# The first side's features loaded as whole rows, four row tiles to a buffer

**Profile.** How to read it: one execution, slowest core, us unless ns; L and a number is a source line. 1 busy time by engine, 2 the same in 40 slices (tenths; PEclk the granted TensorE clock), 3 DMA queues, 4 the chain that set the end, 5 groups by cost and what they waited for, 6 DMA issues and landing times.

```text
span 110.8 us, 1852 instructions
## 1 busy us (share of the span) xinstructions
PE 48.2 (44%) x842; PEld 31.6 (29%) x842; DVE 95.1 (86%) x61; ACT 13.3 (12%) x15; POOL 6.2 (6%) x9
## 2 busy tenths in 40 slices
PE   0097000000199950000079991000089985919960
PEld 0085000000056620000035550000045535909940
DVE  0269999999999968999999999999999999999931
ACT  4269992000000000000000000000000000000000
POOL 8900000000000000000000000000000002010000
PEclk9999999999999997555556999655558999997699
DMA  3999999999999999999999999999999999999200
GB/s 65 384 436 429 425 418 421 425 433 421 429 414 421 431 425 418 425 421 421 429 429 429 405 425 425 433 421 425 421 425 416 407 414 407 405 390 366 78 3 2
DMA packets 6583, 42.15 MB, mean 380 GB/s; under 512 B 784, under 2 KB 1808, under 8 KB 3120
## 3 DMA queue, kind: packets, MB, share of 16 engines
q1 hardware_dynamic: 6528, 41.95, 91.8%
q10 hardware_dynamic: 48, 0.10, 0.3%
HBM read 42.04 MB, written 0.00 MB: 379 GB/s over the span
## 4 chain that ended last, share of the span: by engine, by line
DMA 50%; SPq 17%; PE 17%; DVE 12%; issue 1%
DMA raw<-bfts 50%; SPq L177 16%; PE acc L306 16%; DVE raw L253 11%; SPq L181 1%; PE p_x L323 1%; PE p_x L348 0%; DVE mixed L269 0%; PE p_y L352 0%; DVE y_out L277 0%; DVE x L273 0%; DVE x L275 0%
## 5 line engine op out<-in xcount | busy, mean ns | idle before, releaser
L253 DVE STREAM_TRANSPOSE raw<-raw 128x2560 f32<-128x2560 f32 (+3 forms) x48 | 90.7, 1932 | 5.8 <-DMA raw<-bfts 3.8
L306 PE MATMUL acc<-raw,w_diag 128*32 128x256 f32 (+1 forms) x800 | 42.7, 377 | 53.4 <-DVE raw L253 53.4
L306 PEld LDWEIGHTS acc<-raw,w_diag 128*32 128x32 f32 x800 | 26.8, 123 | 68.8 <-DVE raw L253 32.6
L216 ACT COPY w_diag<-w_cols 32x640 f32<-32x640 f32 x8 | 10.4, 1350 | 1.2 <-DVE w_cols L231 1.1
L219 ACT COPY w_sums<-acc 128x256 f32<-128x256 f32 x1 | 0.4, 373 | 73.7 <-PE acc L306 73.7
L198 POOL TENSOR_TENSOR mixed<-w_sums,mix 128x256 f32<-128x256 f32 x1 | 0.7, 726 | 86.1 <-ACT w_sums L219 86.1
L226 DVE COPY to_all<-small 32x128 f32<-32x128 f32 x1 | 0.7, 749 | 4.9 <-DMA small<-params 4.9
L194 POOL MEMSET w_diag<- 128x5120 f32 x1 | 4.4, 4360 | 0.0
L284 PE MATMUL p_cols<-small,to_all 32*128 32x38 f32 x2 | 0.6, 402 | 5.8 <-DVE to_all L226 5.8
L284 PEld LDWEIGHTS p_cols<-small,to_all 32*128 32x128 f32 x2 | 0.5, 308 | 5.8 <-DMA small<-params 5.8
L297 PE MATMUL acc<-part_row,ftb_all 1*128 1x256 f32 x4 | 2.0, 664 | 0.0
(11 more groups left out here) (29 smaller groups left out, 10.1 us busy)
## 6 DMA issues: line engine op xcount, KB each, us to landing
raw<-wfts SPq DMA_DIRECT2D x16, 1280.0 KB, 20.6
raw<-bfts SPq DMA_DIRECT2D x11, 1280.0 KB, 31.6
raw<-bfts SPq DMA_DIRECT2D x6, 640.0 KB, 24.4
raw<-bfts SPq DMA_DIRECT2D x4, 320.0 KB, 17.2
raw<-bfts SPq DMA_DIRECT2D x8, 160.0 KB, 11.6
small<-params ACTq DMA_DIRECT2D x1, 92.8 KB, 4.2
out<-y_out SPq DMA_DIRECT2D x1, 4.0 KB, 1.4
```

The source lines that it names most:

```text
L216: nc.scalar.copy(diag[:, :, :, s], w_cols[:].rearrange("p b o c -> p c b o")).then_inc(w_ready, 1)
L253: return nc.vector.transpose(part, part)
L306: done = nc.tensor.matmul(acc[side][j * Q:(j + 1) * Q, tile * Q:(tile + tiles) * Q], w_diag[:, half * HALF_B + b].rearrange("p q s o -> p ...
```

**Old kernel.**

| | before |
|---|---|
| median of 3 runs | 112.84 us |
| the profiled execution's own time | 112.59 us |
| its span in the profile | 110.8 us |
| VectorE busy | 95.1 us (86%) |
| TensorE products busy | 48.2 us (44%) |
| bytes moved | 42.15 MB, mean 380 GB/s |
| GB/s in the 2.8 us slices from 5 us to 85 us | 405 to 436 |
| share of 16 DMA engines, SyncE's queue | 91.8% |
| wait of SyncE before the third unit's loads | 18.0 us |
| wait of SyncE before the last unit's loads | 18.7 us |

**Reference program.**

```python
# wfts, bfts: (1024, 5120) f32; stm: (1024, 1); ft_w: (4, 5120); ft_b: (4,)
w = einsum('bf,of->bo', wfts, ft_w) + ft_b          # first side
b = einsum('bf,of->bo', bfts, ft_w) + ft_b          # second side
acc = stm * concat([w, b], 1) + (1 - stm) * concat([b, w], 1)
l1_x = clip(acc, 0, 1)
l2_x = clip(l1_x @ l1_w.T + l1_b, 0, 1)
y = l2_x @ l2_w.T + l2_b                            # (1024, 1)
```

**Modification.** The first side is loaded in eight transfers of whole rows (20 KB for each partition, 2.56 MB each). The row tiles 0 to 3 go to the first buffer and 4 to 7 to the second. VectorE turns each of them in two instructions of 2560 features. TensorE multiplies one group of four tiles after the other, each over all 160 blocks in products of 128 columns. The second side stays as it was: its first half goes to the first buffer once group 0 is multiplied, and its second half, in the same pieces as before, to the second buffer once group 1 is multiplied.

```diff
+        rows = [x[:].rearrange("p (t h) f -> p t (h f)", h=2) for x in raw]
 ...
-            for unit in range(UNITS - 1):
-                side, half = unit % SIDES, unit // SIDES
-                for t in range(TILES):
-                    if unit >= SIDES and t == 0:
-                        sp.wait_ge(unit_done, unit - SIDES + 1)
-                    sp.dma_start(raw[side][:, t], feats[side][:, t, half * HALF_F:(half + 1) * HALF_F]).then_inc(
-                        loaded[unit * TILES + t], 16)
-            sp.wait_ge(unit_done, UNITS - SIDES)
+            for t in range(TILES):
+                sp.dma_start(rows[t // HALF_T][:, t % HALF_T], feats[0][:, t]).then_inc(row_loaded[t], 16)
+            sp.wait_ge(unit_done, 1)
+            for t in range(TILES):
+                sp.dma_start(raw[0][:, t], feats[1][:, t, 0:HALF_F]).then_inc(loaded[t], 16)
+            sp.wait_ge(unit_done, 2)
 ...
-            act.wait_ge(unit_done, 3)
+            act.wait_ge(unit_done, 2)
             nc.scalar.copy(w_sums[:], acc[0][:, 0:N]).then_inc(w_copied, 1)
 ...
+            for t in range(TILES):
+                dve.wait_ge(row_loaded[t], 16)
+                for half in range(2):
+                    part = rows[t // HALF_T][:, t % HALF_T, half * HALF_F:(half + 1) * HALF_F]
+                    nc.vector.transpose(part, part).then_inc(rows_turned, 1)
+            for t in range(TILES):
+                dve.wait_ge(loaded[t], 16)
 ...             (one turn for tiles 0 to 6, two half turns for tile 7, as before)
 ...
+            def multiply_rows(group, half):
+                for b in range(half * HALF_B, (half + 1) * HALF_B):
+                    j = b % NQ
+                    done = nc.tensor.matmul(
+                        acc[0][j * Q:(j + 1) * Q, group * HALF_T * Q:(group + 1) * HALF_T * Q],
+                        w_diag[:, b].rearrange("p q s o -> p (q s o)"),
+                        rows[group][:, :, b * Q:(b + 1) * Q],
+                        start=False, stop=b >= BLOCKS - NQ, skip_group_check=group > 0)
+                return done
 ...
-            for unit in range(UNITS - 1):
-                pe.wait_ge(tiles_turned, unit * TURNS + TILES)
-                multiply(unit, 0, HALF_B // 2)
-                pe.wait_ge(tiles_turned, (unit + 1) * TURNS)
-                multiply(unit, HALF_B // 2, HALF_B // 2, last=unit == UNITS - SIDES).then_inc(unit_done, 1)
+            for group in range(2):
+                pe.wait_ge(rows_turned, (group + 1) * TILES - 1)
+                multiply_rows(group, 0)
+                pe.wait_ge(rows_turned, (group + 1) * TILES)
+                multiply_rows(group, 1).then_inc(unit_done, 1)
+            pe.wait_ge(tiles_turned, TILES)
+            multiply(0, 0, HALF_B // 2)
+            pe.wait_ge(tiles_turned, TILES + 1)
+            multiply(0, HALF_B // 2, HALF_B // 2).then_inc(unit_done, 1)
```

More of the change, by code:

```diff
@@ L24 @@
 HALF_B = HALF_F // Q
+HALF_T = TILES // 2
 UNITS = SIDES * 2
-HALF_T = TILES // 2
 RANGES = ((0, 40), (40, 20), (60, 10), (70, 10))
@@ L117, in evaluate @@
         p_y = ps("p_y", [P, 512])
-        loaded = [sem(f"loaded{k}") for k in range((UNITS - 1) * TILES)]
+        row_loaded = [sem(f"row_loaded{t}") for t in range(TILES)]
+        loaded = [sem(f"loaded{t}") for t in range(TILES)]
         tail_loaded = [sem(f"tail_loaded{k}") for k in range(len(PIECES))]
@@ L131, in evaluate @@
         w_ready = sem("w_ready")
+        rows_turned = sem("rows_turned")
         tiles_turned = sem("tiles_turned")
@@ L153, in evaluate @@
         stored = sem("stored")
-        TURNS = TILES + 1
+        rows = [x[:].rearrange("p (t h) f -> p t (h f)", h=2) for x in raw]
         eye = small[:, S_EYE:S_EYE + Q]
@@ L253, in turn @@
                 return nc.vector.transpose(part, part)
-            for unit in range(UNITS - 1):
[L256 to L262, removed]
+            for t in range(TILES):
[5 more added lines that the diff above has]
+                dve.wait_ge(loaded[t], 16)
+                if t < TILES - 1:
+                    turn(0, 0, HALF_B, t).then_inc(tiles_turned, 1)
+                else:
+                    turn(0, 0, HALF_B // 2, t).then_inc(tiles_turned, 1)
+                    turn(0, HALF_B // 2, HALF_B // 2, t).then_inc(tiles_turned, 1)
             for i, piece in enumerate(PIECES):
@@ L300, in _, with multiply @@
                              start=True, stop=False)
-            def multiply(unit, first, blocks, tile=0, tiles=TILES, last=False, after=False):
-                side, half = unit % SIDES, unit // SIDES
+            def multiply_rows(group, half):
[7 more added lines that the diff above has]
+                return done
+            def multiply(half, first, blocks, tile=0, tiles=TILES, last=False, after=False):
                 for b in range(first, first + blocks):
@@ L306, in multiply @@
                     done = nc.tensor.matmul(
-                        acc[side][j * Q:(j + 1) * Q, tile * Q:(tile + tiles) * Q],
+                        acc[1][j * Q:(j + 1) * Q, tile * Q:(tile + tiles) * Q],
                         w_diag[:, half * HALF_B + b].rearrange("p q s o -> p (q s o)"),
-                        raw[side][:, tile:tile + tiles, b * Q:(b + 1) * Q],
+                        raw[half][:, tile:tile + tiles, b * Q:(b + 1) * Q],
                         start=False, stop=last and b >= first + blocks - NQ, skip_group_check=after)
@@ L339, in _ @@
                 pe.wait_ge(tail_turned, pieces)
-                last = multiply(UNITS - 1, *part, last=i in (FIRST_DONE, len(STEPS) - 1), after=i > FIRST_DONE)
+                last = multiply(1, *part, last=i in (FIRST_DONE, len(STEPS) - 1), after=i > FIRST_DONE)
                 if i == FIRST_DONE:
```

**Effect.** About level: a run takes 0.37% more time than it did.

The changed kernel took 113.18 us (median of 6, 113.00 to 113.31), the kernel before 112.70 us beside it (112.57 to 112.96): a ratio of 1.0037, 95% interval 1.0023 to 1.0052. It is slower by 0.4 to 0.5 us, where 112.4 us was forecast. The profiled execution took 113.08 us, with a span of 111.2 us.

What follows compares the result with a forecast made beforehand. Transfers and VectorE's turns together were taken to bound the kernel. 0.2 us lost by VectorE's backlog and about 0.6 us won by faster whole-row transfers gave 112.4 us, range 111.7 to 113.2 us.

Steps and rivals of the forecast that it cites:

- Transfers and turns bound this kernel together: Whole kernel: nearly all transfer until the last unit's third tile lands at 88.35 us, then VectorE turns without a pause.
- 20 KB gains 1 to 2% over 49 us, 0.5 to 0.9 us: First side's load: whole rows of 20 KB per partition have half the packets for 21 MB, gaining 0.5 to 0.9 us.
- Which brings all later landings forward: Transfers behind the first side's load: the 0.5 to 0.9 us gained by 20 KB rows makes every later landing earlier.
- the 0.6 us won in the sum: First side's load: about 0.6 us won by faster whole-row transfers, set against 0.2 us lost.
- 0.2 us behind the landing that sets the end: VectorE before its last stretch: backlog from whole-row tiles keeps it busy until 88.5 us, losing 0.2 us.
- TensorE stays off that path: Products: group 1 runs from near 57 to near 67 us, and the last loads still start in time.
- The way to the other side: Slower case: 20 KB rows move no faster, VectorE's backlog meets TensorE's half clock at the end: 113.2 us; slower had chance 0.14.

**Why the prediction was wrong.**

**Main cause.** The first transfer in whole rows (20 KB per partition) costs 0.9 to 1.0 us, more than the 0.5 to 0.6 us that the faster transfers behind it win. Shown by four kernels: with only the first row tile back in two transfers of 10 KB per partition, the kernel took 112.38 us, ratio to the kernel before 0.9955 (0.9938 to 0.9973); with only that tile in whole rows and the other seven in halves it took 113.86 us, ratio 1.0093 (1.0072 to 1.0113); with all eight in halves it equalled the kernel before, 1.0002 (0.9993 to 1.0010); the change itself stands at 1.0037. In the traces the first 2.6 MB had landed at 9.92 us before and at 10.55 us after, because one of the 16 DMA engines was 0.58 us behind the next. That engine never caught up: it was 1.06 us behind the first engine at the first row tile and 2.66 us behind it at the landing from which VectorE's last stretch starts, which is late by 0.42 us. The two profiles account for this: 0.6 us lost at the start and 0.4 us at about 40 us, less 0.6 us won by seven faster tiles.

**"Transfers and turns bound this kernel together."** Right: the kernel's end follows one landing, at 88.35 us before and 88.77 us after, with VectorE busy from there.

**"20 KB gains 1 to 2% over 49 us, 0.5 to 0.9 us."** Right in mechanism and size for the steady stream: a row tile came every 6.10 us instead of 6.17 to 6.18 us, 1.2%, and the seven tiles behind the first were worth 0.5 to 0.6 us in the runs.

**"Which brings all later landings forward."** This step failed, and with it the 0.6 us won in the sum. The prediction took a rate from the middle of the stream and applied it from the first byte, so it put the start at nothing; the start cost 0.9 to 1.0 us, and the later landings moved back. A part of that cost came only at 40 us, where an instruction fetch made one landing late: by 1.55 us in the change and 1.56 us with only the first tile whole, but by 1.26 and 1.27 us in the two runs with the first tile in halves, and by 1.19 us before. In the change the engine that was already last took the fetch: its lag behind the first engine went from 1.06 to 2.62 us, and the fifteenth engine stayed 0.5 us behind the first. With only the first tile whole it was so too, from 1.46 to 3.02 us. In the kernel before another engine took it: the former last, 0.46 us behind the first, stood fifteenth after it with 0.47 us. Why the fetch fell on the late engine in both kernels with a whole first tile is not shown.

**VectorE "0.2 us behind the landing that sets the end".** Wrong, by the 0.2 us that it put into the sum. VectorE had worked off its backlog by 82.4 us, and waited 0.18, 0.24 and 0.25 us for the first three tiles of the last unit. Two turns back to back took 5.57 us, not 5.67.

**"TensorE stays off that path."** Right, but not to the microsecond: the second group of four row tiles began at 57.7 us, not near 57, and ended at 71.6 us, not near 67, for the most part because TensorE stopped for 2.49 us within it. The transfers still had the second side's first half ahead of them, and the landings kept their 3.09 us from one to the next, so the last unit's loads lost nothing.

**The way to the other side.** It named 113.2 us. That the measured 113.18 us is so close is luck, since its reasons were others: rows that move no faster, VectorE's backlog, and TensorE's half clock at the end. The rows did move faster, VectorE had no backlog left when the landing that sets the end came, and the granted clock at 102 us was full.

**What to carry to other kernels.**

In this kernel, which streams without a gap, what the start cost was never won back. Where a kernel streams like that, try a first transfer of shorter rows, and long rows only behind it: here 10 KB in place of 20 KB for the first row tile turned a loss of 0.4% into a gain of 0.45%. Read a transfer by its last engine and not by the bytes per second, which hardly showed it (means of 380 and 379 GB/s). And a finer cut of the products brings more instruction fetches. It cost nothing where TensorE had time to spare, and 0.9 us of the profiled span where TensorE set the end.

**What the runs showed of the hardware.**

A small load on another queue came later too. VectorE's first instruction waits for the 93 KB of parameters; the kernel before, then the kernel after:

```profile
4.92 0.75 DVE L226 COPY to_all<-small 32x128 f32<-32x128 f32 x1 [4.92 <-DMA small<-params]
```

```profile
6.75 0.21 DVE L226 COPY to_all<-small 32x128 f32<-32x128 f32 x1 [6.75 <-DMA small<-params]
```

It came 1.8 us later beside 20 KB packets. With the first tile in halves it came at 4.80 and 4.93 us, with only the first whole at 7.08 us. The turning of features was not delayed by it, since every later row tile found VectorE waiting.

TensorE stood still where its instructions were being fetched. In the changed kernel's timeline of TensorE:

```profile
63.83 3.70 PE L309 MATMUL acc<-raw,w_diag 128*32 128x128 f32 x128 [0.19 <-issue]
70.03 1.52 PE L309 MATMUL acc<-raw,w_diag 128*32 128x128 f32 x48 [2.49 <-issue]
```

One 16 KB block of the instruction queue moved from 67.54 to 68.56 us, within that gap of 2.49 us. All five kernels with the added products have such a stop, of 2.46 to 2.50 us, and in each a block starts to move within 0.13 us of its beginning; that TensorE waited for the block is read from this coincidence and was not tested. The Trainium skill, "Runtime: NRT & Kernel Launch", section on instruction fetch mechanics, says that blocks of 16 KiB hold 256 instructions and that the cost of crossing into the next is mostly hidden. The count agrees, three more fetches for 640 more instructions; that the cost is mostly hidden does not hold in these stretches, if the stops are that cost.

Left open: why the first packets of 20 KB took 1.10 to 1.88 us when later ones took 0.77, and why one engine is so much later than the rest. (The first sixteen packets of 10 KB in the kernel before were slow too, 0.38 to 1.43 us against 0.39 later.) With only the first tile whole, the late engine seems to have begun late: fifteen first packets began by 2.70 us and the sixteenth, by the order of the packets, at 3.78 us. Cutting the first tile changes the size of the packets and the number of transfers together, and no run separates the two. A first tile cut still finer was not tried.
